# The last mixture of experts with inverted slots: token rows gathered for each slot, results added to token rows in DRAM

### What does this kernel compute?

```python
def _L3_ffn_ref(x, gate_w, bias, w_gate, w_up, w_down, sg, su, sd):
    E = 32
    K = 6
    H = 256
    I = 128
    CAP = 96
    SCALE = 1.5
...
    scores = jnp.sqrt(jax.nn.softplus(logits))
    _, topk_idx = jax.lax.top_k(scores + bias[None, :], K)
    topk_w = jnp.take_along_axis(scores, topk_idx, axis=1)
    topk_w = topk_w / jnp.sum(topk_w, axis=-1, keepdims=True)
    topk_w = topk_w * SCALE
    eid = topk_idx.reshape(-1)
    onehot = jax.nn.one_hot(eid, E, dtype=jnp.int32)
    pos = jnp.cumsum(onehot, axis=0) - 1
    pos = jnp.take_along_axis(pos, eid[:, None], axis=1)[:, 0]
    valid = pos < CAP
    pos = jnp.where(valid, pos, CAP)
    h_rep = jnp.repeat(h, K, axis=0)
    xb = jnp.zeros((E, CAP + 1, Hd), x.dtype).at[eid, pos].set(h_rep)
    g = jnp.einsum('ech,eih->eci', xb, w_gate)
    u = jnp.einsum('ech,eih->eci', xb, w_up)
    inter = jax.nn.silu(g) * u
    yb = jnp.einsum('eci,ehi->ech', inter, w_down)
    w_slot = jnp.where(valid, topk_w.reshape(-1), 0.0)
    y = yb[eid, pos] * w_slot[:, None]
    routed = y.reshape(-1, K, Hd).sum(axis=1)
    si = jax.nn.silu(h @ sg.T) * (h @ su.T)
    si = jnp.clip(si, -SWIGLU_LIMIT, SWIGLU_LIMIT)
    shared = si @ sd.T
    return (routed + shared).reshape(B, S, Hd)
...
    x = x + _L3_ffn_ref(_layernorm(x, axis=-1), ...)
```

### What does the change do?

The routing no longer makes a slot number per choice. It keeps, for each token and expert, the rank in that expert (or a number that matches no slot) and the weight. For each expert VectorE marks, in a matrix of tokens by 96 slots, which token has which rank (one compare of 128 x 768 elements), and TensorE multiplies these marks by five bf16 columns: two parts of the token's number and three parts of its weight, so each slot finds its token row and its weight. An empty slot is given one of 96 spare rows. Z is stored to DRAM by token with one DMA. GpSimd gathers the 96 rows of an expert straight from it (32 indirect DMAs) into three buffers. ScalarE scales each result row by its weight while it copies it out of PSUM, and GpSimd adds the rows to token rows of one of four tables in DRAM, by the expert's place in its group (32 indirect DMAs with an add); the adds into one table wait for each other. The first table begins as X with the shared expert's output, the others as zeros, cleared at the kernel's start. At the end four DMAs per quarter load the tables (4 MB in all), VectorE adds three times per quarter, and each quarter is stored from within the stage. The diff, cut:

```diff
+class TokenRows:
+
+
+
+    def __init__(self, nc, name, capacity):
+        self.capacity = capacity
+        self.z = nc.dram_tensor(f"{name}_z_rows", (T + P, D), F32, kind="Internal").ap()
+        self.sums = [nc.dram_tensor(f"{name}_sum{j}", (T + P, D), F32, kind="Internal").ap() for j in range(4)]
+
+    def clear(self, sp, zeros, cleared):
+        blocks = [self.z[T:T + P, :], self.sums[0][T:T + P, :]]
+        for s in self.sums[1:]:
+            blocks += [s[n:min(n + 4 * P, T + P), :] for n in range(0, T + P, 4 * P)]
         for block in blocks:
             each = block.shape[0] // P
             sp.dma_start(block.rearrange("(p r) d -> p (r d)", p=P), zeros[:, 0:each * D]).then_inc(cleared, 16)
...
         chain.link(nc.vector.reciprocal(one[:, :], total[:, :]))
-        chain.link(nc.vector.tensor_tensor(score[:, :, :], score[:, :, :], one[:, :].unsqueeze(2)
-                                           .to_broadcast([P, B, E]), ALU.mult))
-
-        for b in range(B):
-            ins = nc.vector.tensor_tensor_scan(pick[:, b, :], sel[:, b, :], sel[:, b, :], 0.0, ALU.add, ALU.bypass)
-        chain.link(ins)
-        chain.link(nc.vector.tensor_tensor(pick[:, :, :], pick[:, :, :], sel[:, :, :], ALU.mult))
+        nc.vector.scalar_tensor_tensor(weight[:, :, :], score[:, :, :], total_scale, one[:, :].unsqueeze(2)
+                                       .to_broadcast([P, B, E]), ALU.mult, ALU.mult).then_inc(weighed, 1)
         dve.wait_ge(pos_ready, 1)
...
+        chain.link(nc.vector.scalar_tensor_tensor(value[:, :, :], pos.rearrange("p (b e) -> p b e", e=E),
+                                                  float(capacity), sel[:, :, :], ALU.is_lt, ALU.mult))
+        chain.link(nc.vector.scalar_tensor_tensor(place[:, :, :], pos.rearrange("p (b e) -> p b e", e=E), -float(2 * P),
                                                   value[:, :, :], ALU.add, ALU.mult))
-        chain.link(nc.vector.scalar_tensor_tensor(score[:, :, :], score[:, :, :], total_scale, value[:, :, :],
-                                                  ALU.mult, ALU.mult))
-        for source, out in ((place, slot_f[:, :]), (score, weight[:, :, :].rearrange("p k b -> p (k b)"))):
-            for k in range(K):
-                ins = nc.vector.scalar_tensor_tensor(of_pick[:, k, :, :], pick[:, :, :], float(k + 1), source[:, :, :],
-                                                     ALU.is_equal, ALU.mult)
-            chain.link(ins)
-            chain.link(nc.vector.tensor_reduce(out, of_pick[:, :, :, :].rearrange("p k b e -> p (k b) e"), AX.X, ALU.add))
-        nc.vector.tensor_scalar(slot[:, :, :].rearrange("p k b -> p (k b)"), slot_f[:, :], float(slots.zero_row), None,
-                                ALU.add).then_inc(picked, 1)
+        nc.vector.tensor_scalar(rank16[:, :, :], place[:, :, :], float(2 * P), None, ALU.add).then_inc(ranked, 1)
 
     return act_part, pe_part, dve_part
...
+        weight, rest = st.sb("weight", [P, B, E]), st.sb("rest", [P, B, E])
+        columns = st.sb("columns", [P, B, E, 5], BF16)
+        rank16, numbers16 = st.sb("rank16", [P, B, E], BF16), st.sb("numbers16", [P, C], BF16)
+        mark = st.sb("mark", [P, 2, GROUP, B, C], BF16)
+        token, spare = st.sb("token", [C, GROUP]), st.sb("spare", [C, GROUP])
+        idx, w_slot = st.sb("idx", [C, E], U32), st.sb("w_slot", [C, E])
+        flat = gate_up[:, :, :, :, :].rearrange("p w e c i -> p (w e c i)")
+        four = lambda part: part.rearrange("p (j b d) -> p j b d", j=4, b=2)
+        sums = [four(flat[:, q * 2048:(q + 1) * 2048]) for q in range(3)]
+        sums += [four(down[:, :, :, :].rearrange("p w e d -> p (w e d)")[:, 0:2048])]
...
+        def found_of(n):
+            return ps_t[0:C, n % 2, 384:384 + 5 * GROUP].rearrange("p (j c) -> p j c", c=5)
+
+        def load_sums(eng, q):
+            for j in range(GROUP):
+                eng.dma_start(sums[q][:, j, :, :], rows3.sums[j][2 * q * P:(2 * q + 2) * P, :]
+                              .rearrange("(b p) d -> p b d", p=P)).then_inc(sums_in[q], 16)
+
+        def store_out(eng, q):
+            eng.wait_ge(out_ready, q + 1)
+            eng.dma_start(a.out.rearrange("b s d -> s b d")[:, 2 * q:2 * q + 2, :], g.X[:, 2 * q:2 * q + 2, :]
+                          ).then_inc(out_done, 16)
+
+        with nc.Block() as block:
 
             @block.sync
             def _(sp):
@@ -2236,43 +2255,69 @@
                                      ).then_inc(w_in[k], 16)
                     sp.dma_start(down[:, k, :, :], w.down[at].rearrange("e p d -> p e d")).then_inc(w_in[k], 16)
 
-                def load_rows(n):
-                    if n >= 2:
-                        sp.wait_ge(turned, n - 1)
-                    sp.dma_start(rows[:, n % 2, :, :], slots.z[n * GROUP * C:(n + 1) * GROUP * C, :]
-                                 .rearrange("(e s) d -> s e d", s=C)).then_inc(rows_in[n % 2], 16)
-
+                sp.wait_ge(z_ready, B)
+                sp.dma_start(rows3.z[0:T, :].rearrange("(b p) d -> p b d", p=P), Z[:, :, :]).then_inc(z_stored, 16)
                 for n in range(WSLOTS):
                     load_weights(n)
-                sp.wait_ge(scattered, 16 * K * B)
-                load_rows(0)
-                load_rows(1)
-                for n in range(G):
-                    if n + 2 < G:
-                        load_rows(n + 2)
-                    if n + WSLOTS < G:
-                        load_weights(n + WSLOTS)
+                sp.wait_ge(s_y_read, B)
+                sp.dma_start(rows3.sums[0][0:T, :].rearrange("(b p) d -> p b d", p=P), g.X[:, :, :]
+                             ).then_inc(x_stored, 16)
+                for n in range(WSLOTS, G):
+                    load_weights(n)
+                for j in range(GROUP):
+                    sp.wait_ge(summed[j], 16 * G)
+                load_sums(sp, 0)
+                load_sums(sp, 2)
+                for q in range(4):
+                    store_out(sp, q)
+                sp.wait_ge(out_done, 16 * 4)
...
 
             @block.gpsimd
             def _(pool):
+                pool.wait_ge(g.earlier_in, 96)
+                nc.gpsimd.tensor_copy(columns[:, :, :, 0:2], g.token_parts[:, :, :].unsqueeze(2).to_broadcast([P, B, E, 2])
+                                      ).then_inc(columns_ready, 1)
                 rstd_of_all(nc, pool, g, means_ready, rstd_ready)
-                pool.wait_ge(z_ready, B)
-                pool.wait_ge(picked, 1)
-
-                for b in range(B):
-                    for k in range(K):
-                        pool.indirect_dma_start(slots.z, bass.IndirectOffsetOnAxis(slot[:, k, b:b + 1], 0), Z[:, b, :],
-                                                None, bounds_check=slots.rows - 1, oob_is_err=False
-                                                ).then_inc(scattered, 16)
-                for k in range(2):
-                    pool.wait_ge(y_stored[k], 16 * (G // 2))
-                for b in range(B):
-                    if b >= GATHERS:
-                        pool.wait_ge(added, (b - GATHERS + 1) * K)
-                    for k in range(K):
-                        pool.indirect_dma_start(got[:, b % GATHERS, k, :], None, slots.y,
-                                                bass.IndirectOffsetOnAxis(slot[:, k, b:b + 1], 0),
-                                                ).then_inc(gathered[b % GATHERS], 16)
+                pool.wait_ge(weighed, 1)
+                nc.gpsimd.tensor_copy(columns[:, :, :, 2], weight[:, :, :]).then_inc(split_chain, 1)
+                pool.wait_ge(split_chain, 1)
+                nc.gpsimd.tensor_tensor(rest[:, :, :], weight[:, :, :], columns[:, :, :, 2], ALU.subtract
+                                        ).then_inc(split_chain, 1)
+                pool.wait_ge(split_chain, 2)
+                nc.gpsimd.tensor_copy(columns[:, :, :, 3], rest[:, :, :]).then_inc(split_chain, 1)
+                pool.wait_ge(split_chain, 3)
+                nc.gpsimd.tensor_tensor(rest[:, :, :], rest[:, :, :], columns[:, :, :, 3], ALU.subtract
+                                        ).then_inc(split_chain, 1)
+                pool.wait_ge(split_chain, 4)
+                nc.gpsimd.tensor_copy(columns[:, :, :, 4], rest[:, :, :]).then_inc(columns_ready, 1)
+
+                def gather(n):
+                    pool.wait_ge(idx_ready, n + 1)
+                    if n >= RSLOTS:
+                        pool.wait_ge(turned, n - RSLOTS + 1)
+                    for j in range(GROUP):
+                        e = n * GROUP + j
+                        pool.indirect_dma_start(rows[:, n % RSLOTS, j, :], None, rows3.z,
+                                                bass.IndirectOffsetOnAxis(idx[:, e:e + 1], 0)
+                                                ).then_inc(rows_in[n % RSLOTS], 16)
+
+                def scatter_add(n):
+                    for j in range(GROUP):
+                        e = n * GROUP + j
```

(207 more changed lines are left out.)

34 lines of the change are left out of this document (13 added, 21 removed).

### What does the profiler show before the change?

The page is one execution under the profiler, slowest core; times in us unless marked ns, Lnnn a source line. Parts: engine busy times, 40 slices in busy tenths (PEclk is TensorE's granted clock), DMA queues, the critical chain, the costliest instruction groups (busy, mean ns, idle before and its releaser), DMA issues. The chain is left out here.

```text
span 1125.6 us, 12382 instructions
## 1 busy us (share of the span) xinstructions
PE 768.8 (68%) x4267; PEld 511.0 (45%) x4268; DVE 531.8 (47%) x1056; ACT 307.7 (27%) x492; POOL 303.2 (27%) x319
## 2 busy tenths in 40 slices
PE   4966559999997354989698999992697620287000
PEld 2423326776774123788546555551453410276000
DVE  4976935655545875788241111116245540022332
ACT  2013524443434342455131222220264200011000
POOL 3941021101006453344045000005000057300771
PEclk9988977877778675599599999995599655599555
DMA  9800000000000000000492111112001411195353
GB/s 328 309 17 1 1 0 1 1 1 1 1 1 1 0 1 20 1 2 1 164 382 71 38 47 37 42 33 75 1 2 54 130 62 39 50 286 177 96 99 67
DMA packets 55607, 74.16 MB, mean 66 GB/s; under 512 B 7500, under 2 KB 46487, under 8 KB 55554
## 3 DMA queue, kind: packets, MB, share of 16 engines
q1 hardware_dynamic: 44866, 55.60, 14.9%
q0 software_dynamic: 6144, 13.54, 4.9%
q10 hardware_dynamic: 4544, 4.33, 1.3%
HBM read 54.80 MB, written 21.89 MB: 68 GB/s over the span
## 5 line engine op out<-in xcount | busy, mean ns | idle before, releaser
L2052 PE MATMUL moe_ps_gu<-arena,moe_rowsT 128*128 x184 | 85.0, 605 | 5.9 <-issue 5.1
L1099 PEld LDWEIGHTS att_ps_o<-v,att_pt 128*128 128x128 f32 x512 | 71.1, 215 | 9.0 <-ACT att_pt L1163 8.3
L1099 PE MATMUL att_ps_o<-v,att_pt 128*128 128x9 f32 x512 | 70.6, 268 | 5.4 <-ACT att_pt L1163 5.3
L2153 DVE TENSOR_TENSOR moe_h<-moe_silu,moe_ps_gu 128x512 f32<-128x512 f32 x23 | 15.8, 688 | 113.7 <-ACT moe_silu L2119 113.7
L2273 POOL DMA_INDIRECT moe_gate_up<-moe_y_slots,moe_slot x48 | 46.2, 962 | 86.0 <-DMA moe_y_slots<-moe_y 71.7
L1208 DVE TENSOR_REDUCE att_top<-att_ps_s 128x8 f32<-128x1024 f32 x32 | 39.0, 1219 | 57.4 <-PE att_ps_s L1077 57.4
L2264 POOL DMA_INDIRECT moe_z_slots<-moe_Z,moe_slot x48 | 46.9, 976 | 54.5 <-DVE moe_slot L1755 40.2
L1163 ACT COPY att_pt<-att_ps_t 128x512 f32<-128x512 f32 x64 | 36.5, 585 | 83.2 <-PE att_ps_t L1089 83.1
L1976 POOL DMA_INDIRECT moe_Z<-moe_y_slots,moe_slot x16 | 15.3, 957 | 154.5 <-DMA moe_y_slots<-moe_y 147.5
L2052 PEld LDWEIGHTS moe_ps_gu<-arena,moe_rowsT 128*128 128x128 f32 x184 | 33.1, 189 | 44.2 <-issue 44.2
L1037 POOL TENSOR_TENSOR att_kbd<-kT,head_of_four 128x512 f32<-128x512 f32 x16 | 16.6, 1044 | 127.7 <-PE att_ps_s L1077 127.7
(11 more groups left out here) (387 smaller groups left out, 1749.4 us busy)
## 6 DMA issues: line engine op xcount, KB each, us to landing
arena<-in_L_gate_up_dram SPq DMA_DIRECT2D x8, 1024.0 KB, 14.7
moe_gate_up<-in_L_gate_up_dram SPq DMA_DIRECT2D x16, 512.0 KB, 5.9
moe_z_slots<-zeros SPq DMA_DIRECT2D x11, 512.0 KB, 8.2
arena<-in_L_down_dram SPq DMA_DIRECT2D x8, 512.0 KB, 12.7
moe_down<-in_L_down_dram SPq DMA_DIRECT2D x8, 512.0 KB, 8.5
moe_rows<-moe_z_slots SPq DMA_DIRECT2D x8, 384.0 KB, 7.4
moe_y_slots<-moe_y ACTq DMA_DIRECT2D x8, 384.0 KB, 6.2
moe_rows<-moe_z_slots SPq DMA_DIRECT2D x23, 128.0 KB, 2.0
```

The lines of the kernel that those rows point to most:

```text
L1099: mm = nc.tensor.matmul(ps_o[:, h * 9:(h + 1) * 9], pt[:, t % 2, r * P:(r + 1) * P], g.v1[:, b, h // 4, :], start=True, stop=True)
L2052: mm = nc.tensor.matmul(ps_gu[:, k, which, :], rowsT[:, k, c, :], gate_up_at(e, c, which), start=(c == 0), stop=(c == DC - 1))
```

### What were the times without the change?

| | |
|---|---|
| time before, median of 3 runs | 1130.29 us (1118.64 to 1132.12) |
| the profiled execution, its own time | 1127.44 us |
| span of the profiled execution | 1125.6 us |
| PE busy, whole span | 768.8 us (68%) |
| DVE busy | 531.8 us (47%) |
| ACT busy | 307.7 us (27%) |
| GpSimd (POOL) busy | 303.2 us (27%) |
| the last mixture, start to end of span | about 866 to 1125.6 us |
| granted TensorE clock, mean of the execution | 0.782 of full speed |

### Faster or slower?

New time over old: 0.9281, so faster.

The changed kernel takes 1048.46 us, the median of four runs (1040.93 to 1061.3); the kernel before took 1131.2 us beside it. The medians differ by about 83 us. The ratio is 0.9281, with a 95% interval of 0.9159 to 0.9402, 7% faster; it compares the fast executions alone, three of the four of each kernel. The profiled execution took 1040.93 us, its span is 1039.1 us.

A forecast was written before the change was run, and what follows sets the result against it. GpSimd was taken to set the pace in the last mixture, with its scatters and gathers. From a span of 1125.6 us: minus 55, plus 34, minus 55 gives 1050, about 1052 us as time; range 1022 to 1085.

The forecast's parts named there:

- The middle term: The groups of the last mixture: 12 us each, 96 us in all instead of 62, so plus 34 us.
- the two others: Before the first turn, minus 55 us; after the groups, a tail of 32 us instead of 87, minus 55 us.
- The first turn: Start of the groups on TensorE: near 920 instead of 975.5 after three rounds of marks, finds and reads, minus 55 us.
- The mark: VectorE's mark of 768 elements before the first turn: about 0.9 us, from 1.75 us for 1,536.
- A group: Each group: 8 indirect DMAs, 10.2 us on GpSimd, plus 32 small matmuls and a read on TensorE's path; 12 us.
- The mis-sized term: Adding scatters on GpSimd in the groups, four per group: priced at 1.28 us each, the same as gathers.
- The loading of the sums: After the last adds: 4 MB at 243 GB/s, 17 us; VectorE's last adds, store and end about 7 us.
- TensorE at the low clock: In the groups, more waiting between small pieces and slower products could add 25 us, most of the upper range.
- The way to the other side: Adds landing in over 20 us: eight rounds 160 us or more, 1125 to 1140 us; within 2% 0.05, slower 0.03.

### Why was the prediction right, and which terms were off?

The prediction gave 1052 us, in a range of 1022 to 1085, and 0.92 for faster; the measured time is 1048.46 us against 1131.2 us before. The main cause is the overlap. Before the change GpSimd's indirect DMAs stood alone at both ends of the last mixture: 48 scatters before TensorE's first group, where it waited 59.3 us, and 48 gathers after its last, 61 us each time. After it nearly the same amount of GpSimd work (85.7 us busy instead of 93.1) is spread over the stage, and GpSimd is busy for 60.6 us while TensorE, VectorE and ScalarE do the groups. With all DMAs of the change kept, but the gathers finished before the groups and the adds begun after them, the stage took 241.2 us instead of 178.2, and the kernel 1117.56 us: of the 80.1 us that the change saves in the stage, 63.0 are lost again without this overlap. About 11 of the 63 are four further gathers that are held up where marks and gathers follow each other closely. The remaining 17 us come from the rest together (the shorter slot selection, fewer DMAs, fewer trips of the rows): 7.3 us lie before the first turn, 3.2 in the groups and 6.6 after them; the causes were not separated.

The sum was near in part by luck. The stage was to lose 55 us before the first turn, gain 34 in the groups and lose 55 after them, 76 less in all; measured, it lost 50.4, gained 19.8 and lost 49.5, 80.1 less. The middle term was 14 us too high, the two others 10 us short of what they claimed.

Point by point, measured from the start of the stage, which is the power for the normalisation's scale on GpSimd; the first turn is TensorE's first transpose of gathered rows:

- The first turn was to come 55 us earlier; it came 50.4 us earlier (57.8 us from the start instead of 108.2). The mark (which token has which rank in an expert) was priced at about 0.9 us, and took 0.89 in every set but the first, whose four took 5.33 us beside GpSimd's work. Two things were not in the term. GpSimd splits the weights into three bf16 parts ahead of the first find (TensorE's product that gives each slot its token), in about 6 us, and TensorE's wait of 6.96 us before that find ends with the split. And marks and finds of a group alternate with the shared expert's products, about 9.3 us from one set of row numbers to the next (899.9, 909.1, 918.4).
- A group was put at 12 us, all eight alike, and the step that failed is what fills them. The prediction priced all eight indirect DMAs of a group at 1.28 us, 10.2 us, and put the rest on TensorE's path. The rounds of GpSimd that hold both gathers and adds came every 11.9 to 12.0 us after a first one of 13.3, but the groups on TensorE took 81.3 us together, 10.2 on average: the first groups came every 8.2 us, and the last adds were left for after them. Measured, a gather of 96 rows costs 1.22 to 1.26 us from start to start and an adding scatter 1.71 to 1.76, so GpSimd's issue alone is the 11.9 us. TensorE alone needs 8.19 us a group, which showed when the adds were held back until all groups were done, and with scatters that only store the stage was 15.9 us shorter. The mis-sized term is the adding scatter, about 0.45 us too low, and it was made up for by work of TensorE that was put on the path and is hidden behind GpSimd.
- So the stretch of the groups, up to TensorE's last product, grew by only 19.8 us, not by 34, while the adds had landed 16.4 us after it and not 8: eight adds were still to be issued. From the first turn to the last add landed it was 97.7 us, where 104 were forecast.
- The loading of the sums was sized right: 4 MB of sums in 17 us, and 7 us for the rest, 24 in all, against 22.7 us from the landing of the last add to the end of the span. In the stretch that holds the loads and the output stores the rate was 231 GB/s, near the 243 GB/s from which the term was worked out.
- TensorE at the low clock was to fill the upper range. The granted clock was 0.90 and 0.82 in the two stretches of the groups, below the 0.97 of the fast stretch before, but GpSimd had no pause above 0.31 us from 933 to 1014.5 us, and TensorE waited 2.9 to 3.8 us for rows in three of the later groups, so its own slowness was off the path.
- The way to the other side, an add that takes over 20 us to land with each one waiting for the one before it in its table, did not come; the 20 us had no row behind it. An add landed 3.4 us after its issue (median). With the adds going to two tables instead of four the stage grew by 11.4 us and two adds into the same table came about 4.1 us apart (8.07 us once, at the first), so a landing with its wait mostly takes about that long, well below the 6.8 us that four issues of 1.71 leave it.

### What carries over to other kernels?

A phase of indirect DMAs is priced by their number times the issue interval of the engine that makes them, and before counting how many a change removes, ask whether another engine could work meanwhile: here the stage took 63 us less when the same DMAs ran beside the groups. Once they run there they can become the pace of the loop, as they did here (11.9 us a round, where TensorE needs 8.19), so each of them has to be priced by kind, an adding one apart from a plain one. Spreading sums over several tables pays as long as the landing of one add, with the wait behind it, is longer than the issues between two adds to its table. With two tables the wait was 4.1 us against 3.4 us of issues, and the stage took 11.4 us more than with four. The price is loading each table at the end: two tables fewer would be 2 MB less, about 9 us at the 231 GB/s of that stretch. That is an estimate, as no kernel here loaded two tables only; by it four tables gain little over two.

### What did the runs show of the hardware?

An adding scatter of 96 rows of 1 KB took GpSimd 1.41 us and, in the kernel whose scatters only store, a plain one 0.92, with a gap of 0.30 us after either. A plain scatter of 128 rows in the kernel before took 0.97 us, so the number of rows mattered little beside the add.

A gather that GpSimd began while VectorE ran the marks (two bf16 operands in SBUF) ended 0.8 to 0.9 us after the last of them. Three lines of the profile after:

```profile
909.21 3.55 DVE L2484 TENSOR_TENSOR moe_mark<-moe_rank,moe_numbers 128x768 bf16<-128x768 bf16 x4
909.57 3.99 POOL L2300 DMA_INDIRECT moe_rows<-moe_z_rows,moe_idx  x1 [1.44 <-DVE moe_idx L2500]
913.86 0.92 POOL L2300 DMA_INDIRECT moe_rows<-moe_z_rows,moe_idx  x1 [0.30 <-issue]
```

The gather lasted until 913.56, where the marks ended at 912.76 and an undisturbed gather takes 0.92. The same held beside three sets of marks of the opening rounds, and beside all seven in the kernel that finished all finds and gathers before the groups, where it delayed the first turn. The Trainium skill, page "SBUF — State Buffer", section "Who interferes with whom", says that a VectorE instruction with two inputs in SBUF contends with a GpSimd instruction that reads SBUF, and adds, as inferred, that such an instruction leaves descriptor generation alone. The first half agrees with these rows. For the second they speak against relying on it, since what was held is an indirect DMA of GpSimd; whether its descriptors waited or its reading of the row numbers, which lie in SBUF, the rows do not tell. Nor is every DMA held to the end of the marks: beside the marks of 936.20 to 939.76 in the groups a gather took 1.21 us and an add 2.04. What decides between the two was not tried.
